# Split projections for batch 1, masks ahead of the scores, and 2 KB load runs in a gated cross-attention layer

## Chip, cores and metric
The kernel runs on all 8 cores of one Trainium2 chip. Each core computes two of the sixteen batches by itself; nothing is exchanged. The metric is the time of one execution in microseconds on the device, for the slowest core. Lower is better.

## What is computed
A Flamingo-style layer: gated cross-attention, then a gated feed-forward part with a router and LoRA experts. Cut to what matters (16 batches, 256 tokens, width 256, 16 heads of 16):

```
n  = layernorm(x)
q, k, v = n @ wq.T, ctx @ wk.T, ctx @ wv.T          # per batch 256x256 @ 256x256
s  = q k^T / 4, causal;  a = softmax(s);  o = (a v) @ wo.T
x  = x + tanh(g_xattn) * o
n2 = layernorm(x)
scores = softmax(n2 @ gate_w.T + gate_b); top 2 of 8 experts
for each chosen e: h = relu(n2 @ wi.T + bi + (n2 @ A[e].T) @ B[e].T); out += gate * (h @ wo2.T + bo)
x  = x + tanh(g_ffn) * out
```

## The kernel before, in words
Raw semaphores order everything. TensorE's order is written out by hand in `STEPS`; a step is one entry such as ("k", 0) (key projection of batch 0), ("v", b, t) (half of a value projection), ("xT", b) (transposes of the normalized x), ("S", n) (scores of group n: four heads, each in a 32-row slot; groups 0 to 3 are batch 0, 4 to 7 batch 1), ("mT", n) (transposes of the row maxima), ("ST", n) (the transposed scores, with the maxima subtracted by a one-row product), ("AV", n) (probabilities times values), ("oT", b, t), ("nT", b), ("wo", b) (back to rows, normalized, output projection), ("x2T", b), ("lga", b) (router and LoRA's first product), ("aT", b), and per pair of feed-forward chunks ("base", b, i), ("up1", b, i), ("up2", b, i), ("down", b, i). `place_fills` gives each step its PSUM banks: S and ST rotate through three pairs of banks, each holding half a group; most others alternate between banks 6 and 7. Before a step writes a bank, `wait_free` waits until the engine that reads the previous content has taken it.

ScalarE, VectorE and GpSimd have orders of their own, also written by hand. ScalarE evacuates xT, k (two copies, one for each half of a slot), q, v, the transposed maxima (`rows`) and AV (`sums`), and does the exponentials (`exps`), the casts to the high part (`split_wi`, `split_ab`) and later the ReLUs. VectorE does the layer norms, the maxima of the scores (`group_max`), the division by the sums, the residual, the router and the low parts. GpSimd does the power of the layer norm (`rstd`), the causal select on the probabilities (`causal_probs`) and the splitting of wi, wb and w2.

The feed-forward products are done in split form already: each fp32 operand is held as a high part of type fp32r and a low part (the rest), and a product is hi*hi + hi*lo + lo*hi (`products`, with `ALL_PARTS`). The projections q, k, v and wo use plain fp32 matmuls (`project`). In `scores`, the scores are written first and the causal mask is added last, as a bf16 product of the identity with the mask (L368), for the two diagonal blocks of each head.

Loads: SP's queue (q1) issues context of batch 0, x of batch 0, wq, x of batch 1, wo, wi, w2 and five small ones; ScalarE's queue (q10) issues wk, wv, context of batch 1, ab and wb. A partition holds rows p and p + 128, so that runs of x and of the 256x256 weights are 1 KB. TensorE runs 16 warm-up products on zeros ahead of its first step.

Of the kernel before, what the change touches and what calls it, by code (L numbers as in the profile page):

```python
# [14 lines left out]
P = 128  # L15
# [20 lines left out]
ROW_SLOTS = 2  # L36
# [24 lines left out]
    ("down", 0, 3), ("down", 1, 0), ("down", 1, 1), ("down", 1, 2), ("down", 1, 3),  # L61
# [7 lines left out]
def fills_of(step):  # L69

    kind = step[0]
    if kind in ("S", "ST"):
        return [(kind, step[1], half) for half in range(2)]
    if kind == "v":
# [44 lines left out]
WHERE, NUMBER, TAKING, BEFORE = place_fills()  # L119
ALL_PARTS = ((0, 0), (0, 1), (1, 0))  # L120
# [14 lines left out]
def flamingo_layer(nc, x, ctxT, g_xattn, g_ffn, wqT, wkT, wvT, woT, wiT, bi, w2T, bo, abT, bT, gate_b, out):  # L135
    with ExitStack() as ctx:
# [6 lines left out]
        def pair(name, n, cols):  # L143
# [8 lines left out]
        wi, w2 = pair("wi", DK, FF), pair("w2", CHUNKS, D)  # L152
        ab_in, wb_in = sb("ab_in", [P, DK, NAB]), sb("wb_in", [P, 1, FF])
# [59 lines left out]
            sem(n) for n in ("zeros_set", "maxima_clear", "consts", "pool_step", "own_half_set"))  # L213
        ab_hi, wi_hi, wb_hi, w2_hi = (sem(n) for n in ("ab_hi", "wi_hi", "wb_hi", "w2_hi"))
# [56 lines left out]
        x_rows = x.rearrange("(b t p) d -> b p t d", p=P, t=T)  # L271
        out_rows = out.rearrange("(b t p) d -> b p t d", p=P, t=T)
        c_cols = ctxT.rearrange("(n p) (b t) -> b p n t", p=P, b=NB)

        def by_rows(w):
            return w.rearrange("(n p) c -> p n c", p=P)

# [26 lines left out]
        def _(pe):  # L304
# [39 lines left out]
            def scores(n):  # L344
# [11 lines left out]
                for t in (1, 0):  # L356
                    for j in range(SLOTS):
                        fill = ("S", n, j // 2)
                        if t == 1 and j % 2 == 0:
                            wait_free(pe, fill)  # L360
                        rows = slice(SLOT * j, SLOT * (j + 1))
                        dst = score_banks(fill)[:, j % 2, P:EDGE] if t == 1 else score_banks(fill)[:, j % 2, 0:P]
                        mm(dst, q[rows, m, t * P:(t + 1) * P], k[rows, m, 0:(t + 1) * P], start=(t == 1), stop=False,  # L363
                           skip_group_check=True)
                for j in range(SLOTS):
                    fill = ("S", n, j // 2)
                    edge = score_banks(fill)[:, j % 2, :].rearrange("p (n w) -> p n w", w=P)[:, 0:3:2, :]
                    last = mm(edge, ident_b[:], causal[:].to_broadcast([P, T, P]), start=False, stop=True, skip_group_check=True)  # L368
                    if j % 2 == 1:
                        last.then_inc(full_sem(fill), 1)  # L370
# [26 lines left out]
            def step(s):  # L397
                kind = s[0]
                if kind == "S":
                    scores(s[1])  # L400
                    return
                if kind == "ST":
# [6 lines left out]
                if kind == "v":  # L409
                    t, fill = s[2], ("v", b)  # L410
                    ps = ps_of(fill)
                    if t == 0:
# [20 lines left out]
                if kind == "k":  # L433
# [10 lines left out]
                elif kind in ("xT", "x2T"):  # L444
                    for t in range(T):
                        pe.wait_ge(xn_ready if kind == "xT" else xn2_ready, T * b + t + 1)
                        for m in range(DK):
                            last = nc.tensor.transpose(ps[:, m * SEQ + t * P:m * SEQ + (t + 1) * P],  # L448
                                                       xn[:, T * b + t, m * P:(m + 1) * P], ident[:])
# [19 lines left out]
                elif kind == "oT":  # L469
                    t = s[2]  # L470
                    by_head = ps.rearrange("p (m j a c) -> p m a j c", m=DK, j=SLOTS, a=PER_SLOT)
                    for g in range(GROUPS):
                        if t == 0:
                            wait_taken(pe, ("AV", GROUPS * b + g))
                        last = nc.tensor.transpose(by_head[:, g // PER_SLOT, g % PER_SLOT], raw[b][:, g, t * P:(t + 1) * P],  # L475
# [42 lines left out]
        def _(act):  # L518
# [15 lines left out]
            def xT_rows(b):  # L534
                evacuate(("xT", b), xT[b][:], halves(ps_of(("xT", b))))
# [81 lines left out]
            act.dma_start(wk[:], by_rows(wkT)).then_inc(wk_loaded, 16)  # L617
            act.dma_start(wv[:], by_rows(wvT)).then_inc(wv_loaded, 16)
# [13 lines left out]
            xT_rows(1)  # L632
            exps(0)
# [381 lines left out]
```

## Time and profile before
| | |
|---|---|
| time, three runs | 103.47, 112.68, 113.49 us (median 112.68) |
| profiled execution, its own time | 103.4 us |
| its span on the slowest core (core 3) | 101.7 us |
| spans of the eight cores | 98.9 to 101.7 us |
| TensorE clock granted, mean | 0.996 to 1.000 of full speed |
| TensorE matmuls busy | 95.1 us, 93% |
| VectorE / ScalarE / GpSimd busy | 53.9 / 43.7 / 33.7 us |
| moved by DMA | 5.67 MB |

The span is from the first to the last instruction on a core; the execution's time has 1.7 us more around it. Busy is the sum of an engine's instruction times. TensorE's matmuls overlap each other, so a record's duration (0.38 us for a 256-column fp32 one) is longer than the distance between two of them. The chain that ended last gives distances, since it follows who released whom.

### The profile page before, as it was taken

How to read it: one execution, taken by the hardware profiler on the slowest of the kernel's cores; microseconds unless marked ns; L12 is line 12 of the kernel's file. 1: busy time of each engine (PE TensorE's matmuls, PEld its weight loads, DVE VectorE, ACT ScalarE, POOL GpSimd, SP SyncE). 2: the span in 40 equal slices, each digit the busy share in tenths (PEclk: the TensorE clock that was granted, in tenths of full speed). 3: DMA queues.
4: the chain of work that ended last, by engine and by line, in shares of the span. 5: the costliest groups of instructions: out<-in, count | busy, mean ns of one | idle time of the engine just before them, and what ended most of it. 6: DMA issues, size and time to landing. Idle time of an engine off the chain costs nothing.

```text
span 101.7 us, 2353 instructions; the slowest of 8 cores (98.9 to 101.7 us)
## 1 busy us (share of the span) xinstructions
PE 95.1 (93%) x936; PEld 79.0 (78%) x936; DVE 53.9 (53%) x169; ACT 43.7 (43%) x89; POOL 33.7 (33%) x65
## 2 busy tenths in 40 slices
PE   5996769999999999999999999999999999999990
PEld 1336467677878767878767989899999999999980
DVE  4002650860716018688942554346795397798921
ACT  0220047459374871532399114413730628645400
POOL 6400220009996569999189600002000000000000
PEclk9999999999999999999999999999999999999999
DMA  0979999711000000000000000000000000000113
GB/s 9 182 201 313 298 325 338 237 24 47 0 0 6 0 0 10 3 0 0 6 0 3 6 0 0 0 0 0 0 6 0 0 0 6 0 0 0 57 46 106
DMA packets 5227, 5.67 MB, mean 56 GB/s; under 512 B 864, under 2 KB 4832, under 8 KB 5216
## 3 DMA queue, kind: packets, MB, share of 16 engines
q1 hardware_dynamic: 3984, 4.07, 13.4%
q10 hardware_dynamic: 1232, 1.45, 5.0%
q8 instruction: 7, 0.11, 0.4%
q14 instruction: 4, 0.03, 0.1%
HBM read 5.00 MB, written 0.52 MB: 54 GB/s over the span
## 4 chain that ended last, share of the span: by engine, by line
PE 84%; DMA 8%; DVE 3%; issue 1%; POOL 1%; ACT 1%; SPq 0%
PE psum L310 26%; PE psum L320 12%; PE psum L337 11%; PE psum L363 8%; DMA xin<-in_x 8%; PE psum L385 7%; PE psum L467 6%; PE psum L368 4%; PE psum L448 2%; PE psum L455 2%; PE psum L475 2%; PE psum L393 2%; PE psum L497 1%; PE psum L481 1%; DVE stats L700 1%
## 5 line engine op out<-in xcount | busy, mean ns | idle before, releaser
L895 POOL TENSOR_SCALAR_AFFINE_SELECT scratch<-scratch 128x256 f32<-128x256 f32 x32 | 11.9, 411 | 11.7 <-ACT scratch L554 11.7
L720 DVE TENSOR_REDUCE maxima<-psum 128x2 f32<-128x256 f32 x16 | 6.7, 421 | 16.2 <-PE psum L368 16.2
L554 ACT ACTIVATE scratch<-psum 128x768 f32<-128x768 f32 x16 | 12.1, 809 | 4.5 <-PE psum L393 4.4
L721 DVE TENSOR_REDUCE maxima<-psum 128x2 f32<-128x512 f32 x16 | 10.9, 683 | 0.0
L931 POOL TENSOR_TENSOR norm<-norm,minus_half 128x2 f32<-128x2 f32 x4 | 2.8, 694 | 23.8 <-DVE norm L705 23.8
L602 ACT ACTIVATE scratch<-psum,bi_sb 128x256 f32<-128x256 f32 x16 | 6.5, 473 | 7.5 <-PE psum L310 6.7
L310 PE MATMUL psum<-x2T_hi,wi_hi 128*128 128x256 f32 x32 | 9.4, 293 | 0.0
L310 PE MATMUL psum<-aT_hi,wb_hi 128*128 128x256 f32 x32 | 9.3, 291 | 0.0
L310 PE MATMUL psum<-x2T_hi,wi_lo 128*128 128x256 f32 x32 | 9.0, 282 | 0.0
L310 PE MATMUL psum<-aT_hi,wb_lo 128*128 128x256 f32 x32 | 9.0, 282 | 0.0
L310 PE MATMUL psum<-x2T_lo,wi_hi 128*128 128x256 f32 x32 | 9.0, 281 | 0.0
L337 PE MATMUL psum<-w_hi,h_hi 128*128 128x256 f32 x32 | 9.0, 281 | 0.0
L337 PE MATMUL psum<-w_lo,h_hi 128*128 128x256 f32 x32 | 9.0, 281 | 0.0
L310 PE MATMUL psum<-aT_lo,wb_hi 128*128 128x256 f32 x32 | 9.0, 281 | 0.0
L337 PE MATMUL psum<-w_hi,h_lo 128*128 128x256 f32 x32 | 9.0, 280 | 0.0
L363 PE MATMUL psum<-k,q 32*128 32x256 f32 (+1 forms) x128 | 8.9, 349 | 0.0
L363 PEld LDWEIGHTS psum<-k,q 32*128 32x128 f32 x128 | 6.8, 184 | 2.5 <-issue 1.6
L385 PE MATMUL psum<-q,k 32*128 32x128 f32 (+1 forms) x128 | 8.6, 349 | 0.0
L614 ACT ACTIVATE h_hi<-scratch,bi_sb 128x256 fp32r<-128x256 f32 x16 | 7.2, 503 | 3.2 <-PE psum L337 3.2
L385 PEld LDWEIGHTS psum<-q,k 32*128 32x128 f32 x128 | 6.5, 184 | 2.3 <-issue 1.8
L815 DVE SCALAR_TENSOR_TENSOR h_lo<-scratch,bi_sb,h_hi 128x256 fp32r<-128x256 f32 x16 | 7.0, 480 | 1.1 <-ACT h_hi L614 1.0
L512 PE MATMUL psum<-zeros 128*128 128x512 bf16 x16 | 6.2, 573 | 1.3 <-DVE zeros L826 1.3
(104 smaller groups left out, 212.1 us busy)
## 6 DMA issues: line engine op xcount, KB each, us to landing
wi_in<-in_wiT SPq DMA_DIRECT2D x2, 512.0 KB, 13.2
w_in<-in_w2T SPq DMA_DIRECT2D x1, 1024.0 KB, 15.1
xin<-in_x SPq DMA_DIRECT2D x2, 256.0 KB, 9.1
wb_in<-in_bT ACTq DMA_DIRECT2D x1, 512.0 KB, 12.3
out<-x SPq DMA_DIRECT2D x4, 128.0 KB, 1.7
wk<-in_wkT ACTq DMA_DIRECT2D x1, 256.0 KB, 7.6
cin<-in_ctxT SPq DMA_DIRECT2D x1, 256.0 KB, 7.2
wv<-in_wvT ACTq DMA_DIRECT2D x1, 256.0 KB, 8.5
```

What stands on the lines that cost most here:

```text
L310: last = mm(dst, lhs[a](i), rhs[b](i), start=first, stop=True, skip_group_check=True)
L320: last = mm(dst, lhs(i), rhs(i), start=first and i == 0, stop=True, skip_group_check=True)
L337: last = mm(result(b, t), a[:, slot, t * P:(t + 1) * P], w2[w][:, c, :], start=(c == 0 and k == 0 and t < banks), stop=True, skip_group_ch ...
L363: mm(dst, q[rows, m, t * P:(t + 1) * P], k[rows, m, 0:(t + 1) * P], start=(t == 1), stop=False, skip_group_check=True)
L385: mm(dst, k[rows, m, kt * P:(kt + 1) * P], q[rows, m, kt * P:SEQ], start=(kt == 0), stop=False, skip_group_check=True)
L554: nc.scalar.activation(probs[:, n % PROB_SLOTS, 2 * half:2 * half + 2, :], score_banks(fill)[:, :, 0:EDGE], ACT.Exp, scale=SCALE).then_inc ...
L602: last = nc.scalar.activation(relu1[:, n % HSLOTS, j, :], ps_of(fill)[:, j * SEQ:(j + 1) * SEQ], ACT.Relu, bias=bi_sb[:, c:c + 1])
L614: nc.scalar.activation(h_hi[:, slots_of(n).start + j, :], hidden[:, n % HSLOTS, j, :], ACT.Identity, bias=bi_sb[:, c:c + 1]).then_inc(h_hi ...
L720: v.tensor_reduce(maxima[n % 2][:, 0, at], ps[:, :, 0:P], AX.X, ALU.max, negate=True)
L721: v.tensor_reduce(maxima[n % 2][:, 1, at], ps[:, :, P:EDGE], AX.X, ALU.max, negate=True).then_inc(taken_sem(fill), 1)
L815: v.scalar_tensor_tensor(out=h_lo[:, slots_of(n).start + j, :], in0=hidden[:, n % HSLOTS, j, :], scalar=bi_sb[:, c:c + 1], in1=h_hi[:, slo ...
L895: p_.affine_select(out=blk, in_=blk, pattern=[[0, T], [1, P]], compare_op=ALU.is_ge, fill=0.0, base=0, channel_multiplier=-1).then_inc(mas ...
```

## The change
- **Split projections.** k, v and q of batch 1 are done with `products`, three fp32r matmuls for each fp32 matmul. For that wq, wk, wv, the context of batch 1 and xT of batch 1 are split: ScalarE casts the high part, VectorE subtracts for the low part. Batch 0's projections and wo stay as they were.
- **Masks first.** A new step ("mask", n) writes the mask products with start=True and takes over the wait for the banks; the scores are then added with start=False, and the last score product signals the bank full.
- **2 KB runs.** x, wq, wk and wv are laid out with rows 2p and 2p + 1 on partition p, so that one run is 2 KB. The context's rows are paired likewise, but its runs stay 1 KB. The transposes of xT read and write with a step of two elements (`pairs_of`) so that the contraction order agrees; those of oT read with a step of two. The load of wq moves from SP's queue to ScalarE's, behind wv and ahead of batch 1's context.
- **Orders.** All four written orders change, and there are three `max_row` buffers instead of two.

```
-ROW_SLOTS = 2
+ROW_SLOTS = 3
 STEPS = [
-    ("k", 0), ("v", 0, 0), ("xT", 0), ("q", 0), ("v", 0, 1), ("S", 0), ("xT", 1), ("S", 1), ("mT", 0), ("ST", 0), ("mT", 1),
-    ("k", 1), ("S", 2), ("v", 1, 0), ("ST", 1), ("v", 1, 1), ("S", 3), ("mT", 2), ("AV", 0), ("ST", 2), ("mT", 3), ("q", 1),
...
+    ("k", 0), ("v", 0, 0), ("v", 0, 1), ("xT", 0), ("q", 0), ("mask", 0), ("xT", 1), ("S", 0), ("k", 1), ("mask", 1),
+    ("S", 1), ("mT", 0), ("ST", 0), ("mT", 1), ("mask", 2), ("S", 2), ("q", 1), ("ST", 1), ("v", 1, 0), ("mask", 3),
+    ("S", 3), ("mT", 2), ("v", 1, 1), ("mask", 4), ("S", 4), ("AV", 0), ("mT", 3), ("ST", 2), ("AV", 1), ("ST", 3),
...
-        x_rows = x.rearrange("(b t p) d -> b p t d", p=P, t=T)
-        c_cols = ctxT.rearrange("(n p) (b t) -> b p n t", p=P, b=NB)
+        x_rows = x.rearrange("(b p t) d -> b p t d", p=P, t=T)
+        c_cols = ctxT.rearrange("(p n) (b t) -> b p n t", p=P, b=NB)
+        def pairs_of(a):
+            return a.rearrange("p (q n) -> p n q", n=T)
...
-            sp.dma_start(wq[:], by_rows(wqT)).then_inc(wq_loaded, 16)
...
-                        mm(dst, q[rows, m, t * P:(t + 1) * P], k[rows, m, 0:(t + 1) * P], start=(t == 1), stop=False,
-                           skip_group_check=True)
+                        last = mm(dst, q[rows, m, t * P:(t + 1) * P], k[rows, m, 0:(t + 1) * P], start=False, stop=True,
+                                  skip_group_check=True)
+                        if t == 0 and j % 2 == 1:
+                            last.then_inc(full_sem(fill), 1)
+            def masks(n):
                 for j in range(SLOTS):
                     fill = ("S", n, j // 2)
+                    if j % 2 == 0:
+                        wait_free(pe, fill)
                     edge = score_banks(fill)[:, j % 2, :].rearrange("p (n w) -> p n w", w=P)[:, 0:3:2, :]
-                    last = mm(edge, ident_b[:], causal[:].to_broadcast([P, T, P]), start=False, stop=True, skip_group_check=True)
+                    mm(edge, ident_b[:], causal[:].to_broadcast([P, T, P]), start=True, stop=False, skip_group_check=True)
...
+                if kind == "k" and b == 1:
+                    pe.wait_ge(proj_split[K], 1)
+                    pe.wait_ge(c1_split, 1)
+                    for m in range(DK):
+                        last = products(ps[:, m * SEQ:(m + 1) * SEQ], cols(wk_r, m * P, P), cols(c1, 0, SEQ), DK, m == 0)
...
+                                last = nc.tensor.transpose(pairs_of(ps[:, m * SEQ:(m + 1) * SEQ])[:, t, :],
+                                                           pairs_of(xn[:, T * b + t, :])[:, m, :], ident[:])
...
+            def split_c1():
+                act.wait_ge(c_loaded[1], 16)
+                copy(c1[0][:], cin[:, :, SEQ:2 * SEQ]).then_inc(c1_hi, 1)
+            def split_proj(i):
+                act.wait_ge((wq_loaded, wk_loaded, wv_loaded)[i], 16)
+                copy((wq_r, wk_r, wv_r)[i][0][:], (wq, wk, wv)[i][:]).then_inc(proj_hi[i], 1)
...
-            act.dma_start(wk[:], by_rows(wkT)).then_inc(wk_loaded, 16)
-            act.dma_start(wv[:], by_rows(wvT)).then_inc(wv_loaded, 16)
+            act.dma_start(wk[:], by_pairs(wkT)).then_inc(wk_loaded, 16)
+            act.dma_start(wv[:], by_pairs(wvT)).then_inc(wv_loaded, 16)
+            act.dma_start(wq[:], by_pairs(wqT)).then_inc(wq_loaded, 16)
             act.dma_start(cin[:, :, SEQ:2 * SEQ], c_cols[1]).then_inc(c_loaded[1], 16)
...
             xT_rows(0)
+            values(0)
+            split_proj(K)
+            split_c1()
             keys(0, 0)
             queries(0)
-            values(0)
+            xT_rows(1)
             keys(0, 1)
-            split_ab()
+            split_proj(V)
+            keys(1, 0)
             split_wi(0)
             split_wi(1)
             rows(0)
-            xT_rows(1)
+            split_proj(Q)
+            keys(1, 1)
             exps(0)
...
+            proj_low(K)
+            c1_low()
+            xT1_lo_rows()
             group_max(0)
             group_max(1)
+            proj_low(V)
+            proj_low(Q)
             group_max(2)
...
             rstd(1)
-            causal_probs(0)
-            ab_low()
             w2_high(0)
-            w2_high(1)
-            w2_high(2)
-            wi_low(0)
             wb_high(0)
             wb_high(1)
+            causal_probs(0)
+            wi_low(0)
+            causal_probs(1)
             wb_low(0)
...
```

## Rows read from the trace of the kernel before
**Rows 1.** The page: busy time of engines, share of the span, instructions.
```profile
PE 95.1 (93%) x936; PEld 79.0 (78%) x936; DVE 53.9 (53%) x169; ACT 43.7 (43%) x89; POOL 33.7 (33%) x65
```
**Rows 2.** The chain that ended last, core 3: start us, us, what.
```profile
1.30 8.16 DMA xin<-in_x
...
12.02 0.78 PE psum L448 x4
...
13.55 2.83 PE psum L320 x12
16.38 0.86 PE psum L363 x16
17.25 0.54 PE psum L368 x4
17.79 0.44 PE psum L448 x4
18.23 1.46 PE psum L363 x14
...
20.05 0.43 DVE maxima L720
...
21.13 0.50 PE psum L385 x4
...
22.60 1.73 PE psum L320 x8
```
**Rows 3.** The same chain on core 1, the fastest core.
```profile
core 1 of [0, 1, 2, 3, 4, 5, 6, 7], span 98.9 us
...
10.70 2.83 PE psum L320 x12
```
**Rows 4.** The chain on core 3, from 27 us on.
```profile
27.81 1.06 PE psum L320 x4
...
45.49 1.24 PE psum L363 x14
...
62.77 1.43 PE psum L310 x12
```
**Rows 5.** Groups of instructions by shape, ScalarE and VectorE: busy us, mean ns | idle.
```profile
L531 ACT ACTIVATE k<-psum,own_half 128x512 f32<-128x512 f32 x4 | 2.6, 692 | 0.0
L520 ACT ACTIVATE wi_hi<-wi_in 128x512 fp32r<-128x512 f32 x4 | 2.4, 638 | 0.0
```
```profile
L721 DVE TENSOR_REDUCE maxima<-psum 128x2 f32<-128x512 f32 x16 | 10.9, 683 | 0.0
...
L745 DVE TENSOR_TENSOR x2T_lo<-psum,x2T_hi 128x512 fp32r<-128x512 f32 x2 | 1.4, 692 | 2.4 <-ACT x2T_hi L520 2.4
```
**Rows 6.** The timeline: start us, us, instruction, in brackets idle before and releaser.
```profile
8.48 1.97 PE L320 MATMUL psum<-cin,wk 128*128 128x256 f32 x8 [1.05 <-DMA wk<-in_wkT]
...
14.34 0.73 DVE L708 TENSOR_SCALAR xn<-xin,moments,norm 128x256 f32<-128x256 f32 x2 [0.81 <-POOL norm L931]
```
**Rows 7.** DMA issues, SP's and ScalarE's context: KB, us from issue to landing.
```profile
cin<-in_ctxT SPq DMA_DIRECT2D x1, 256.0 KB, 7.2
...
cin<-in_ctxT ACTq DMA_DIRECT2D x1, 256.0 KB, 9.7
```
**Rows 8.** DMA from 3 to 7, 7 to 10, and queues from 10 to 12 us.
```profile
DMA packets 735, 0.71 MB, mean 178 GB/s; under 512 B 38, under 2 KB 735, under 8 KB 735
```
```profile
DMA packets 998, 0.95 MB, mean 318 GB/s; under 512 B 56, under 2 KB 992, under 8 KB 998
```
```profile
q10 hardware_dynamic: 276, 0.32, 47.9%
q1 hardware_dynamic: 283, 0.27, 47.7%
```
**Rows 9.** Busy us of PE, PEld, DVE, ACT, POOL from 15 to 25 us.
```profile
15.00:25.00 10.00, 9.95 (x103) 7.51 (x101) 3.98 (x9) 6.76 (x14) 1.89 (x5) 1.00 0.53 172
```

More of the change, by code:

```diff
@@ L51 @@
 STEPS = [
[9 rows of a table removed]
-    ("down", 0, 3), ("down", 1, 0), ("down", 1, 1), ("down", 1, 2), ("down", 1, 3),
[10 rows of a table added]
+    ("down", 0, 3), ("up2", 1, 3), ("down", 1, 0), ("down", 1, 1), ("down", 1, 2), ("down", 1, 3),
 ]
@@ L73, in fills_of @@
         return [(kind, step[1], half) for half in range(2)]
+    if kind == "mask":
+        return [("S", step[1], half) for half in range(2)]
     if kind == "v":
@@ L119 @@
 WHERE, NUMBER, TAKING, BEFORE = place_fills()
+Q, K, V = range(3)
 ALL_PARTS = ((0, 0), (0, 1), (1, 0))
@@ L152, in flamingo_layer @@
         wi, w2 = pair("wi", DK, FF), pair("w2", CHUNKS, D)
+        wq_r, wk_r, wv_r = (pair(n, DK, D) for n in ("wq_r", "wk_r", "wv_r"))
+        c1 = pair("c1", DK, SEQ)
+        xT1 = pair("xT1", DK, SEQ)
         ab_in, wb_in = sb("ab_in", [P, DK, NAB]), sb("wb_in", [P, 1, FF])
@@ L213, in flamingo_layer @@
             sem(n) for n in ("zeros_set", "maxima_clear", "consts", "pool_step", "own_half_set"))
+        c1_hi, xT1_hi, proj_hi = sem("c1_hi"), sem("xT1_hi"), [sem(f"proj_hi{i}") for i in range(3)]
+        c1_split, proj_split = sem("c1_split"), [sem(f"proj_split{i}") for i in range(3)]
         ab_hi, wi_hi, wb_hi, w2_hi = (sem(n) for n in ("ab_hi", "wi_hi", "wb_hi", "w2_hi"))
@@ L401, in step @@
                     return
+                if kind == "mask":
+                    masks(s[1])
+                    return
                 if kind == "ST":
@@ L411, in step @@
                     ps = ps_of(fill)
+                    if b == 1:
+                        if t == 0:
+                            wait_free(pe, fill)
+                            pe.wait_ge(proj_split[V], 1)
+                            pe.wait_ge(c1_split, 1)
+                        last = products(ps[:, t * D:(t + 1) * D], cols(c1, t * P, P), cols(wv_r, 0, D), DK, t == 0)
+                        if t == T - 1:
+                            last.then_inc(full_sem(fill), 1)
+                        return
                     if t == 0:
@@ L432, in step @@
                     wait_free(pe, s)
-                if kind == "k":
+                if kind == "k" and b == 1:
+                    pe.wait_ge(proj_split[K], 1)
+                    pe.wait_ge(c1_split, 1)
+                    for m in range(DK):
+                        last = products(ps[:, m * SEQ:(m + 1) * SEQ], cols(wk_r, m * P, P), cols(c1, 0, SEQ), DK, m == 0)
+                elif kind == "q" and b == 1:
+                    pe.wait_ge(proj_split[Q], 1)
+                    wait_taken(pe, ("xT", b))
+                    for m in range(DK):
+                        last = products(ps[:, m * SEQ:(m + 1) * SEQ], cols(wq_r, m * P, P), cols(xT1, 0, SEQ), DK, m == 0)
+                elif kind == "k":
                     pe.wait_ge(wk_loaded, 16)
@@ L447, in step @@
                         for m in range(DK):
-                            last = nc.tensor.transpose(ps[:, m * SEQ + t * P:m * SEQ + (t + 1) * P],
-                                                       xn[:, T * b + t, m * P:(m + 1) * P], ident[:])
+                            if kind == "xT":
+                                last = nc.tensor.transpose(pairs_of(ps[:, m * SEQ:(m + 1) * SEQ])[:, t, :],
+                                                           pairs_of(xn[:, T * b + t, :])[:, m, :], ident[:])
+                            else:
+                                last = nc.tensor.transpose(ps[:, m * SEQ + t * P:m * SEQ + (t + 1) * P],
+                                                           xn[:, T * b + t, m * P:(m + 1) * P], ident[:])
                 elif kind == "mT":
@@ L474, in step @@
                             wait_taken(pe, ("AV", GROUPS * b + g))
-                        last = nc.tensor.transpose(by_head[:, g // PER_SLOT, g % PER_SLOT], raw[b][:, g, t * P:(t + 1) * P],
+                        last = nc.tensor.transpose(by_head[:, g // PER_SLOT, g % PER_SLOT], pairs_of(raw[b][:, g, :])[:, t, :],
                                                    ident[:].rearrange("p (j c) -> p j c", j=SLOTS))
@@ L534, in xT_rows @@
             def xT_rows(b):
-                evacuate(("xT", b), xT[b][:], halves(ps_of(("xT", b))))
+                if b == 0:
+                    evacuate(("xT", b), xT[b][:], halves(ps_of(("xT", b))))
+                else:
+                    wait_full(act, ("xT", b))
+                    copy(xT1[0][:], halves(ps_of(("xT", b)))).then_inc(xT1_hi, 1)
             def queries(b):
@@ L631, in _ @@
             rows(0)
-            xT_rows(1)
+            split_proj(Q)
+            keys(1, 1)
             exps(0)
+            split_wi(2)
             rows(1)
-            split_wi(2)
-            keys(1, 0)
-            keys(1, 1)
+            queries(1)
+            exps(1)
+            split_ab()
+            values(1)
+            gate_tanh()
+            rows(2)
             split_wi(3)
-            exps(1)
-            values(1)
-            rows(2)
+            rows(3)
             sums(0)
-            rows(3)
             exps(2)
-            queries(1)
+            sums(1)
             exps(3)
-            sums(1)
-            gate_tanh()
+            rows(4)
             sums(2)
-            rows(4)
             sums(3)
@@ L656, in _ @@
             exps(5)
+            rows(7)
             sums(4)
-            rows(7)
             exps(6)
@@ L740, in residual, with xT1_lo_rows, c1_low, proj_low @@
                 wait_taken(dve, fill)
+            def xT1_lo_rows():
+                fill = ("xT", 1)
+                dve.wait_ge(xT1_hi, 1)
+                v.tensor_tensor(xT1[1][:], halves(ps_of(fill)), xT1[0][:], ALU.subtract).then_inc(taken_sem(fill), 1)
+            def c1_low():
+                dve.wait_ge(c1_hi, 1)
+                v.tensor_tensor(c1[1][:], cin[:, :, SEQ:2 * SEQ], c1[0][:], ALU.subtract).then_inc(c1_split, 1)
+            def proj_low(i):
+                dve.wait_ge(proj_hi[i], 1)
+                v.tensor_tensor((wq_r, wk_r, wv_r)[i][1][:], (wq, wk, wv)[i][:], (wq_r, wk_r, wv_r)[i][0][:],
+                                ALU.subtract).then_inc(proj_split[i], 1)
             def x2T_lo_rows(b):
```

48 lines of the change are left out of this document (24 added, 24 removed), and 14 rows, old and new, of the table STEPS.

## The prediction
> **What bounds the kernel now.** I first read the engines' shares: TensorE (PE) is busy for 93% of the span, VectorE for 53% [rows 1]. Then I read the chain that ended last, in order of time, on the slowest core. It has three parts. Up to 12.02 us it waits for x of batch 0, which lands at 9.46 us (1.30 + 8.16), and for its layer norm. From 12.02 to 13.55 it is four transposes and their evacuation. From 13.55 us it is almost nothing but TensorE [rows 2]. Comparing cores shows how rigid that last part is: on core 3 the query projection of batch 0 starts at 13.55 and the span ends at 101.7, so 88.15 us follow; on core 1 it starts at 10.70 and the span is 98.9, so 88.2 us follow [rows 2, 3]. The time is therefore: when q of batch 0 may start on the worst core, plus TensorE's work, plus TensorE's stalls. The profiled execution took 103.4 us with a span of 101.7, so 1.7 us lie outside and I keep them. The median of the three runs shown is 112.68, but one of them is 103.47; I forecast against 103.4, for an execution like the profiled one.
>
> Where does TensorE stall after 13.55? The second score group needs 1.46 us for what the first did in 0.86, then the chain goes over VectorE's maxima (20.05 until TensorE resumes at 21.13) [rows 2]. Later the second half of the values takes 1.06 us where half a projection is 0.87, and scores take up to 1.24 us instead of 0.86 [rows 2, 4]. In the feed-forward part rows follow at an even pace (12 products in 1.43 us, 0.12 each) [rows 4], with no stall worth a step.
>
> **Part 1: batch 1's projections as three products.** One fp32 matmul shows as two instructions: a whole projection of four fp32 matmuls is 8 records and 1.73 us [rows 2], so 0.43 us for each matmul. The split form replaces each by three fp32r products, at 1.43/12 = 0.12 us [rows 4], or 0.36. A projection goes from 1.73 to 1.43: 0.3 us saved, three times (k, v, q of batch 1), **-0.9 us**, all on TensorE and therefore on the path.
> The split costs elsewhere. ScalarE gets four casts of 128x512 from SBUF at 0.64 us (three weights, one context), 2.6 us; VectorE gets five subtractions at 0.69 us (the nearest row subtracts from PSUM), 3.5 us [rows 5]. Both engines have room over the span, but not at 13 to 24 us, so I walk through that stretch below.
>
> **Part 2: the order at the start.** Today TensorE does k and half of v, then sits until the layer norm is ready at 12.02; k starts at 8.48, released by the load of wk [rows 6]. The change puts the second half of v there too: k and v are 3.5 us, so the transposes start at 8.48 + 3.5 = 12.0. That is when they start now, so this half (0.87 us) has become free. In its old place, between q and the first scores, now stand the first masks (0.54) and batch 1's transposes (0.44), which today come after the scores [rows 2].
> Who delays the first scores? On ScalarE, queries(0) now stands behind values(0), the cast of wk, the cast of the context and keys(0,0). The evacuation of xT ends just ahead of q's start, at 13.4. From there stand 0.60 (an evacuation of a whole bank, a little under a cast) + 0.64 + 0.64 + 0.69 = 2.57, so queries(0) starts at 16.0 and ends at 16.6 [rows 2, 5]. TensorE's q, masks and transposes end at 13.55 + 1.73 + 0.98 = 16.3. The scores start at 16.6, where today it is 16.38, but with 0.98 us of later work done: **-0.75 us**.
>
> **Part 3: masks first, k(1) earlier.** The masks' number and cost stay; they only come ahead of their scores. What counts is what stands beside VectorE's maxima. VectorE ends batch 1's norm at 15.07 [rows 6], then two subtractions (to 16.5), then xT1's, which waits for ScalarE's copy until 17.2 and ends at 17.9. Maxima 0 run from there to 19.9 (two pairs of 0.43 and 0.68 with some overlap, near 2 us) [rows 2, 5]; today they begin at nearly the same time. TensorE meanwhile does scores 0 to 17.5, k(1) to 18.9, masks 1 and scores 1 to 20.3, so the 0.6 us of today's second score group is filled. The transposed scores 0 need a bank that the first half of maxima 1 frees, at about 21.15, as now (21.13). They end near 22.3 and the second transposed maxima at 22.65. Today TensorE begins k(1) at 22.60 and ends it at 24.33 [rows 2]; then it is done already, so TensorE is 1.7 us ahead. Of these, 0.3 are k(1)'s products and 0.75 part 2; **-0.65 us** are filled stalls.
> Behind it the third masks wait for the bank that the first exponentials free, to about 23.1: a new stall, **+0.35 us**; today k(1) covered it. The stall of 0.2 in the second half of v(1) goes, **-0.2 us**. Later scores lose 0.2 to 0.4 us three times today (row 45.49 is the longest) [rows 4]; masks now wait for the same banks, so I leave them as they are, with a bound of -0.8 if all go and +0.8 if they double. ScalarE's queue is the risk: by my walk it is busy without a gap from 13.4 to about 24, and wk's, wv's and wq's casts stand ahead of rows(0) and keys(1,1). GpSimd is full from 25 us on, and AV 3 and AV 4 meet their causal selects within 0.3 us. A third max_row buffer adds no work. In the feed-forward part the total of TensorE's work is the same and nothing stalls now, so its new order can give nothing: 0 to +0.5, I take 0.
>
> **Part 4: the loads.** They set when k and the norm start. wk, wv, wq and x go in half as many packets of 2 KB; context stays at 1 KB. wq leaves SP's queue, so x of batch 1 moves up there by 256 KB, and on ScalarE's queue wq stands ahead of batch 1's context. That context lands today 9.7 us after its issue; 256 KB more at 318 GB/s are 0.8 us, so 12.4 us, and ScalarE first waits for it at 14.65: covered by 2 us [rows 7, 8]. wq is third in its queue before and after, and q needs it only at 13.5 us: no cost.
> How do the queues share the engines? From 10 to 12 us q1 moved 283 packets and q10 276, with different bytes [rows 8]: packets alternate, whatever their size. Then the first context (256 packets of 1 KB) shares with wk and wv at twice the bytes per packet, and some 250 KB more go ahead of it and of x. At 318 GB/s that is 0.8 us, at the 178 GB/s of the first stretch 1.4 us. Today it lands 7.2 us after an issue at 0.8, at 8.0, and k starts at 8.48 [rows 6, 7], so k would start 0.4 to 1.0 us later. If instead packets, not bytes, limit that first stretch (178 GB/s, far under what follows [rows 8]), x has a quarter fewer packets ahead of it and k may start 0.4 us earlier. I take **+0.2 us**, nearer the even trade, and keep -0.4 to +1.0.
> The Trainium skill (DMA: Bandwidth & Descriptors, Specifications) puts line rate at transfers of 512 B and more, so doubling 1 KB would win nothing; by it this term would be zero without the sharing.
>
> **Sum.** -0.9 - 0.75 - 0.65 + 0.35 - 0.2 + 0.2 = -1.95; with the walk's rounding I write -2.0. 103.4 - 2.0 = **101.4 us**, on a span of 99.7.
>
> **Rivals.**
> (A) The context is late: packets alternate and bytes bind, k(0) starts 1 us later or more. Then 101.4 + 0.8 = 102.2, up to 102.6. For it speaks the packet count of rows 8, against it that wk and x need fewer packets. Chance 0.2.
> (B) The transposes slow down. Batch 0's and 1's xT now write every second column of PSUM. Four contiguous ones take 0.44 us [rows 2]; if each took twice as long, eight cost 0.9 us: 102.3. No row has such a stride. A 128-column transpose already takes 0.11 us, about what 256 columns of a product take, which leaves room. Chance 0.08. The Trainium skill (SBUF — State Buffer, Door 1: The DMA port swizzle) says that PSUM access which isn't contiguous slows matmuls significantly; no row here shows it.
> (C) Slower than before: ScalarE becomes the bound from 13 us on. It is busy for 6.76 us of the ten from 15 to 25 [rows 9]; with 2.6 us of casts that would be 9.4. If its queue runs late, each pair of exponentials holds its banks longer, and TensorE stalls once per score group. At 0.4 us in each of the eight groups that is 3.2, and 101.4 + 3.2 = 104.6. It decides from 0.25 us a group on (2.0 us in all). Against it: the first cast falls beside q's projection, where ScalarE only waits today, and casts of wi and ab that lie in that stretch now are moved behind it. Chance 0.08.
> (D) More stalls go than I filled: the later three (0.8) go too and packets bind at the start (-0.6 against my term). 100.0. For it speaks that the new order keeps a block of 128-row work beside every wait. Chance 0.22.
> (E) The forecast, 100.7 to 101.9. Chance 0.42.
>
> **How the numbers follow.** Two per cent of 103.4 is 2.07, so 101.33 is the border of what a measurement can tell; it runs through my likeliest case. Faster by over 2%: all of D and a little over half of E, 0.46. Slower by over 2% means above 105.5, so the upper half of C, 0.04. Within 2%: 0.50. The range reaches down to D's 99.7 and up past A and B to 103.0; outside stay most of C and D's lower tail.
>
> **What the next profile would show.** Part 1 is right if the split projections of batch 1 take 1.43 us each. Part 2: the first xT transposes follow v without a gap and S(0) starts 3.0 to 3.1 us after q. Part 3: k(1) lies beside maxima 0, and TensorE still resumes the transposed scores at the first half of maxima 1. Part 4: packets from 3 to 7 us, and which load releases k. The rigid remainder, from q's start to the end of the span, should shrink from 88.15 to about 86. The forecast is wrong if q's start on the slowest core moves by more than 1 us either way, or if ScalarE's queue shows as the releaser of TensorE's waits.

## The result, and the profile after
The first timing of the changed kernel gave 112.58 us (median of 4 runs, 112.38 to 114.57), the kernel before 108.08 (median of 4, 103.32 to 113.49). The ratio was 1.093, 95% interval 1.066 to 1.121: slower, and outside the forecast range. This number can only be understood with the granted clock beside it. In every execution of the changed kernel that is on record from this timing (six), at least two cores ran TensorE at 0.82 to 0.83 of full clock. Of the four executions of the kernel before, two took 112.68 and 113.49 us, the other two 103.3 and 103.5; their clocks aren't on record. These are the cores' rows of the changed kernel's profiled execution (span, mean clock):

```profile
core 3: 99.5 us, clock 0.999
core 4: 110.7 us, clock 0.832
core 5: 110.4 us, clock 0.832
core 6: 99.2 us, clock 1.000
```
And this is core 4 by stretches (busy us of PE, PEld, DVE, ACT, POOL, then the granted clock, DMA share, GB/s):

```profile
10.00:11.00 1.00, 0.46 (x3) 0.06 (x1) 0.41 (x2) 0.00 (x0) 0.56 (x1) 1.00 0.99 268
11.00:12.00 1.00, 0.84 (x4) 0.62 (x4) 0.99 (x4) 0.06 (x1) 0.00 (x0) 0.94 1.00 337
12.00:13.00 1.00, 0.32 (x1) 0.34 (x2) 0.42 (x3) 1.00 (x3) 0.45 (x1) 0.81 0.94 275
13.00:100.00 87.00, 86.58 (x854) 74.43 (x853) 47.92 (x138) 41.97 (x87) 30.09 (x52) 0.81 0.09 26
```
From just before 12 us the clock stands at 0.81 to the end, which is neither half nor full clock; it falls ahead of q of batch 0, and cores 4 and 5 take 11 us longer than the others. Six cores of the same execution kept 0.998 or more, and theirs are the spans that say what the change does: 99.2 to 100.4 us, where the kernel before had 98.9 to 101.7.

Timed again the changed kernel took 102.13 us (12 runs), the kernel before 103.32: ratio 0.988 [0.984, 0.992]. A third timing, on another chip, gave 101.75 against 103.30, 0.987 [0.982, 0.992]. (Here and below a time is the median of all executions, while a ratio leaves the slow ones out.) So the change makes the kernel 1.2 to 1.3% faster where the clock stays up, which is below the 2% that the forecast took as the border of a difference. The forecast was 101.4.

The chain that ended last on core 3, at full clock, answers to [rows 2] and [rows 4] (start us, us, what):

```profile
11.27 0.48 PE psum L490 x4
...
12.52 1.97 PE psum L335 x8
14.48 0.44 PE psum L388 x4
14.92 0.48 PE psum L490 x4
15.40 0.86 PE psum L376 x16
16.26 1.62 PE psum L325 x12
17.88 0.45 PE psum L388 x4
18.34 0.88 PE psum L376 x14
...
19.23 0.42 DVE maxima L782
...
20.31 0.50 PE psum L403 x4
...
21.41 0.82 ACT scratch L603
...
22.27 0.39 PE psum L388 x2
...
26.19 0.91 PE psum L325 x6
...
28.79 0.71 PE psum L325 x6
...
35.16 0.82 ACT scratch L603
...
36.03 0.39 PE psum L388 x2
...
42.53 0.43 DVE maxima L782
...
43.61 0.39 PE psum L388 x2
...
44.87 1.92 PE psum L335 x8
```
L335 is the fp32 projection, L325 the product of parts, L388 a mask, L490 xT, L376 the scores, L403 the transposed ones. The transposes follow v without a gap (so on cores 0, 3 and 5; the others wait 0.5 to 1.0 us for the layer norm), q starts at 12.52, the scores 2.9 us later, k(1) lies beside maxima 0, and the transposed scores resume behind the first half of maxima 1: the prediction's walk. Further down are three places where the chain leaves TensorE between the halves of a group's masks: at 21.41 and 35.16 for the exponentials, at 42.53 for the maxima. The first is the new wait that the prediction priced at 0.35 us; the two others it had left at the size of the old ones.

Below, the **remainder** is a core's span less its start of q of batch 0, read on cores at full clock. Before it was 88.15 to 88.39 us; in the changed kernel 86.9 to 87.1, so about 1.3 less. The forecast was 86, about 2.15 less.

### The profile page after: what moved, and what is told of

The parts are those of the page before. It is cut to its first block, busy times and chain, and to the rows that moved or that the text cites. A ratio compares the mean times of both kernels' runs of the same rounds, so it can differ in the third digit from the quotient of the medians.

```text
span 110.7 us, 2385 instructions; the slowest of 8 cores (99.2 to 110.7 us)
## 1 busy us (share of the span) xinstructions
PE 104.8 (95%) x948; PEld 88.2 (80%) x948; DVE 57.0 (51%) x174; ACT 46.2 (42%) x93; POOL 33.9 (31%) x65
## 4 chain that ended last, share of the span: by engine, by line
PE 85%; DMA 6%; ACT 2%; DVE 2%; POOL 1%; issue 1%; SPq 1%; ACTq 0%
PE psum L325 31%; PE psum L352 12%; PE psum L403 8%; PE psum L376 7%; PE psum L512 6%; PE psum L335 6%; DMA xin<-in_x 6%; PE psum L388 4%; PE psum L500 2%; PE psum L520 2%; PE psum L411 2%; ACT scratch L603 1%; PE psum L490 1%; PE psum L542 1%; PE psum L493 1%; PE psum L526 1%
## 5 line engine op out<-in xcount | busy, mean ns | idle before, releaser
L325 PE MATMUL psum<-aT_hi,wb_hi 128*128 128x256 f32 x32 | 10.2, 318 | 0.0
L325 PE MATMUL psum<-x2T_hi,wi_hi 128*128 128x256 f32 x32 | 10.1, 315 | 0.0
L403 PE MATMUL psum<-q,k 32*128 32x128 f32 (+1 forms) x128 | 9.9, 397 | 0.0
L325 PE MATMUL psum<-aT_lo,wb_hi 128*128 128x256 f32 x32 | 9.8, 305 | 0.0
L325 PE MATMUL psum<-x2T_lo,wi_hi 128*128 128x256 f32 x32 | 9.8, 305 | 0.0
L325 PE MATMUL psum<-x2T_hi,wi_lo 128*128 128x256 f32 x32 | 9.8, 305 | 0.0
L325 PE MATMUL psum<-aT_hi,wb_lo 128*128 128x256 f32 x32 | 9.8, 305 | 0.0
L403 PEld LDWEIGHTS psum<-q,k 32*128 32x128 f32 x128 | 7.4, 214 | 2.3 <-issue 1.5
L376 PE MATMUL psum<-k,q 32*128 32x128 f32 (+1 forms) x128 | 8.8, 395 | 0.0
L376 PEld LDWEIGHTS psum<-k,q 32*128 32x128 f32 x128 | 6.6, 214 | 2.3 <-issue 1.9
L512 PE MATMUL psum<-scratch,v_ones 128*32 128x128 f32 (+1 forms) x128 | 7.6, 374 | 0.0
L876 DVE SCALAR_TENSOR_TENSOR scratch<-psum,minus_bi,scratch 128x256 f32<-128x256 f32 x16 | 6.8, 477 | 1.4 <-PE psum L325 1.3
```

The source lines that it names most:

```text
L325: last = mm(dst, lhs[a](i), rhs[b](i), start=first, stop=True, skip_group_check=True)
L376: last = mm(dst, q[rows, m, t * P:(t + 1) * P], k[rows, m, 0:(t + 1) * P], start=False, stop=True, skip_group_check=True)
L403: mm(dst, k[rows, m, kt * P:(kt + 1) * P], q[rows, m, kt * P:SEQ], start=(kt == 0), stop=False, skip_group_check=True)
L512: last = mm(ps[SLOT * j:SLOT * (j + 1), kt * P:SEQ], v_ones[:, v0:v0 + SLOT], src, start=(kt == 0), stop=(kt == 1), skip_group_check=True)
L876: last = v.scalar_tensor_tensor(out=hidden[:, n % HSLOTS, j, :], in0=ps_of(fill)[:, j * SEQ:(j + 1) * SEQ], scalar=minus_bi[:, c:c + 1], i ...
```

## The experiments
All are timed beside the kernel before, in four sessions, each on one chip.

**The changed kernel again.**


> The changed kernel unaltered, timed again beside the kernel before, to see what its 112.6 us are made of. Theory T1 (the change did what was forecast, and the whole excess is the granted clock of some cores): cores whose clock stays at 1.00 show spans of 98.5 to 101 us, cores granted about 0.83 show about 110.5, and no executions lie between; if the low clock comes by chance and not from the change, some of five executions have all eight cores at 1.00 and take about 101 us, as often as the kernel before has. Theory T2 (the change itself draws the low clock): in every execution at least two cores are granted about 0.83 and the time stays at 112 to 114 us, while the kernel before has executions near 103.4. Theory T3 (the change lengthens TensorE's chain by itself): cores at full clock would also be above 102 us.


102.13 us (101.5 to 104.12, 12 runs), ratio 0.988 [0.984, 0.992]. No core at 0.83. In 9 of 12 all cores kept full clock, in the other three one or two cores showed 0.983 and the time was near 104. T1 stands for this chip; T3 falls, since no core at full clock was above 100.8 us.

> The changed kernel unaltered once more, to see whether the clock of about 0.83 on two or more cores that made its first executions 112.4 to 114.6 us belongs to it. Theory T1 (not the change; it comes and goes with the chip): no execution shows it, or the kernel before shows it in the same calls; time 102.1. Theory T2 (the change draws it): it is back in several executions while the kernel before stays at 103.3.


101.75 us (101.28 to 102.13, 6 runs), ratio 0.987 [0.982, 0.992], all cores at full clock. In three of the four later sessions the kernel before had single executions of 108.8, 111.6 and 131.9 us, with clocks of 0.91 and 0.87 on the four cores of one die and 0.67 to 0.86 on all eight. So low clocks come without the change. Whether the change made them likelier in the first timing (6 of 6 executions, against 2 of 4 of the kernel before as far as their times tell) isn't settled: no later run met a clock of 0.83.

**Without the split.** k, v and q of batch 1 by `project`, no casts, no low parts.
```
-                if kind == "k" and b == 1:
...
-                        last = products(ps[:, m * SEQ:(m + 1) * SEQ], cols(wk_r, m * P, P), cols(c1, 0, SEQ), DK, m == 0)
...
-            split_proj(K)
-            split_c1()
...
-            proj_low(K)
-            c1_low()
-            xT1_lo_rows()
```


> The changed kernel with batch 1's projections back to plain fp32 products, and without the casts and subtractions of wq, wk, wv, context and xT; masks, loads and orders as changed. By the forecast's first term cores at full clock get 0.6 to 0.9 us longer than the changed kernel's (99.4 to about 100.2), less what the casts cost. If the split products (denser use of TensorE) draw the low clock, executions with all cores at full clock appear, near 102 us; if the orders or the loads do, two or more cores stay at 0.83 in all executions and the time at 112 to 114.


103.18 us, ratio 1.001 [0.998, 1.004]; remainder 88.0 to 88.4. The split products are worth 1.05 us in the time and 1.2 in the remainder. More telling is the other side: loads, masks and orders together give 0.14 us, within the noise, where the forecast had -0.75 - 0.65 + 0.35 - 0.2 + 0.2 = -1.05. This is k(1) in this kernel's chain (core 5):

```profile
17.06 1.92 PE psum L335 x8
```
It takes 1.92 us directly behind 32-row scores, where it took 1.73 behind a transpose [rows 2]; the products take 1.62 in the same place and, in the feed-forward part, 1.44. The difference of 0.3 is as forecast, both prices are 0.19 higher.

**Loads.** The changed kernel with the old loads (wk, wv, x, out, the context and the transposes go back to rows p and p + 128 as well):
```
+            sp.dma_start(wq[:], by_rows(wqT)).then_inc(wq_loaded, 16)
             sp.dma_start(xin[:, T:2 * T, :], x_rows[1]).then_inc(x_loaded[1], 16)
...
-            act.dma_start(wq[:], by_pairs(wqT)).then_inc(wq_loaded, 16)
```


> The changed kernel with the loads as before: 1 KB runs, wq on SP's queue ahead of x of batch 1, transposes without the step of two. The forecast gave the loads +0.2 us (-0.4 to +1.0) on the slowest core; cores at full clock should spread again as before (98.9 to 101.7), so about 97 to 99.7 here. If the loads let all cores start TensorE's work closer together and that draws the low clock, executions with all eight cores at 1.00 appear, with a time of 101 to 102 us; otherwise it stays at 112 to 114.


102.69 us, ratio 0.995 [0.991, 0.998], 0.56 above the changed kernel. The trace shows what needs the new loads (core 3: the chain, then the timeline):

```profile
2.31 10.79 DMA xin<-in_x
```
```profile
15.73 0.67 PE L494 MATMUL psum<-ident,xn 128*128 128x128 f32 x4 [1.82 <-DVE xn L770]
```
x of batch 1 lands at 13.1 us, and as its transposes now stand ahead of the first scores, TensorE waits 1.8 us for them. That core isn't the slowest, though. On core 7, with 101.2 us, this wait is 0.4 us; it is also late at the start, with k held up for 0.9 us by wk and q starting at 13.76, where the changed kernel's latest start in the same session is 13.04. So the 0.56 us have two sources, x of batch 1 and the first loads, and the run doesn't part them.

The kernel before with only the new loads:


> The kernel before with only the loads of the change (2 KB runs, wq moved to ScalarE's queue, pairing in the transposes). On the slowest core at full clock: 101.7 plus 0.2, with -0.4 to +1.0. If the loads draw the low clock, no execution has all cores at full clock and the time is 112 to 114; if the split products or the orders do, this kernel has executions of 103 to 104 us as often as the kernel before.


106.46 us, ratio 1.033 [1.026, 1.039]: 3.1 us slower. Three to five cores of every execution show less than full clock. Core 3, TensorE's timeline and stretches:

```profile
12.21 0.83 PE L454 MATMUL psum<-ident,xn 128*128 128x128 f32 x4 [2.30 <-DVE xn L718]
13.81 3.75 PE L325 MATMUL psum<-xT,wq 128*128 128x256 f32 x8 [0.78 <-ACT xT L529]
```
```profile
12.00:13.00 1.00, 0.79 (x4) 0.63 (x4) 1.00 (x4) 0.00 (x0) 0.00 (x0) 1.00 0.89 328
13.00:14.00 1.00, 0.22 (x2) 0.22 (x2) 0.55 (x4) 0.93 (x2) 0.30 (x1) 0.52 1.13 300
14.00:19.00 5.00, 5.00 (x12) 3.65 (x12) 0.73 (x2) 0.84 (x2) 0.39 (x1) 0.50 0.98 341
```
k and half of v are done early, x isn't there yet, TensorE idles for 2.3 us and again for 0.8, and from 13 us it is granted 0.50, its lower level of 1.2 GHz, until after 19 us. q takes 3.75 us instead of 1.97. That agrees with the Trainium skill (TensorE: Matmul & The Clock Gate, What's actually happening), by which the slow clock is the resting state and activity lifts it.

The length of the gap alone doesn't decide. Of the same execution, this is q on core 0, behind gaps of 1.51 and 0.78 us, and on core 6, behind 0.88 and 0.78:

```profile
12.18 1.97 PE L325 MATMUL psum<-xT,wq 128*128 128x256 f32 x8 [0.78 <-ACT xT L529]
```
```profile
11.91 3.59 PE L325 MATMUL psum<-xT,wq 128*128 128x256 f32 x8 [0.78 <-ACT xT L529]
```
Cores 0, 1 and 7 kept full clock with first gaps of 1.1 to 1.5 us, cores 4 and 6 lost it with 0.75 and 0.88. So the "1.2 us or more" in the next expectation is no border.

Two kernels test whether the idle stretch is the cause. First, the same with the second half of v ahead of xT:


> The kernel before with the change's loads and with the second half of the values ahead of the transposes. With the loads alone the time was 106.5 us and cores that had sat idle for 1.2 us or more ahead of xT were granted 0.5 of the clock from about 12 us on. Theory C (the idle stretch of TensorE takes the clock): with 0.87 us of the idle time filled most cores keep 1.00 and the time falls to 102.5 to 104.0. Theory L (the loads themselves cost 3 us, the clock is a sideshow): it stays at 106.


103.66 us, ratio 1.004 [1.000, 1.009]; one low core in 4 of 11 executions, none in the rest. Second, with work that nobody needs:
```
+                if s == ("xT", 0):
+                    for _ in range(6):
+                        mm(bank[7], zeros[:, 0:P], zeros[:], start=True, stop=True)
```


> The kernel before with the change's loads (106.5 us) and six products of zeros (512 columns, 0.22 us each, 1.3 us in all) directly ahead of xT of batch 0; they feed nothing. Theory C (TensorE's idle stretch ahead of q loses the clock, and the clock makes up the loss): most cores keep a granted clock of 1.00, and although work was only added the time falls to 103.5 to 104. Theory L (the loads cost by themselves): 106.5 or more.


103.81 us (103.48 to 104.03, 10 runs), ratio 1.007 [1.003, 1.010], and no core below 0.99 in any execution. Adding 1.3 us of needless work took 2.65 us off (106.46 to 103.81, in two sessions whose kernel before agrees within 0.04). Theory C holds in this form: with the idle stretch filled the clock stays. The 0.45 us left over the kernel before lie in the remainder, 88.7 to 89.0.

**v first, alone** (one entry of `STEPS` moved):


> The kernel before with only this: the second half of batch 0's values stands ahead of the transposes of xT. On a core whose k starts 3.5 us ahead of xT the half is free there, but nothing now covers q's evacuation of 0.6 us, so S(0) starts about 2.45 us behind q instead of 2.76: 0.3 us gained. On cores that waited less for xT it is lost again. Time 103.0 by the forecast; 103.3 or more if the slowest core is one that doesn't wait.


103.29 us, ratio 1.003 [1.000, 1.007]. The scores start 2.65 us behind q instead of 2.76, as TensorE now waits for ScalarE's copy of q where the half of v stood. The 0.1 us lasts (the second layer norm's transposes start 38.83 us behind q on core 3, where it was 38.95), but in the remainder, 88.1 to 88.3, and in the time it is too small to tell. The half of v is off the path and next to nothing comes of it alone.

**Masks.** Last, in the changed kernel, and first, in the kernel before (the same edit the other way round). The first of the two:
```
-                    mm(edge, ident_b[:], causal[:].to_broadcast([P, T, P]), start=True, stop=False, skip_group_check=True)
+                    last = mm(edge, ident_b[:], causal[:].to_broadcast([P, T, P]), start=False, stop=True, skip_group_check=True)
+                    if j % 2 == 1:
+                        last.then_inc(full_sem(fill), 1)
```


> The changed kernel, but the mask products come behind each group's scores as before (start=True on the scores); split products, loads and orders as changed. The forecast priced the move of the masks itself at nothing, so the time should be that of the changed kernel, 102.1 us, within 0.3. The rival that explains the missing gain: entering whole-array work right behind the 32-row score products costs 0.1 to 0.2 us each time, and masks first moves this price from the bf16 masks to the costlier step behind. Then this kernel is faster by up to 0.8 us. If it is slower by over 0.3 us, masks first earns something by beginning ahead of q's evacuation, 0.44 us of it in group 0.


101.89 us, ratio 0.991 [0.987, 0.994]; remainder 87.0 to 87.1, the changed kernel's. In the new order the place of the masks is worth nothing. The trace shows why. These are k(1), the scores of groups 2 and 5, and wo in the chain of core 5:

```profile
17.43 1.43 PE psum L325 x12
...
22.63 1.42 PE psum L378 x14
...
36.42 1.47 PE psum L378 x14
...
45.91 1.73 PE psum L335 x8
```
With masks between them and the scores, k(1) and wo cost 0.19 us less than in the changed kernel, 1.43 and 1.73. The scores take it back: groups 2 to 7 take 1.64 us more than 0.87 each, where it was 0.81 in the kernel before.


> The kernel before with only this: each group's mask products stand directly ahead of its scores. By the forecast no change, 103.3 us within 0.3. By the rival (the price of leaving the 32-row form falls on the costlier next step) slower by 0.3 to 0.8 us.


103.65 us, ratio 1.007 [1.003, 1.011]; remainder 88.6 to 89.0 on the cores at full clock, 0.5 worse. In the old order it costs.

**Do the waits at the masks hold the missing gain?** AV of group 2 moved ahead of masks 5, then q(1) ahead of masks 2:
```
-    ("mT", 4), ("mask", 5), ("S", 5), ("AV", 2), ("AV", 3), ...
+    ... ("mT", 4), ("AV", 2), ("mask", 5), ("S", 5), ("AV", 3), ...
```


> The changed kernel with AV of group 2 ahead of the masks of group 5 instead of behind the scores. In the changed kernel TensorE waits 0.4 us there, between the halves of the masks, for the bank that the exponentials of group 3 free. Theory W (the missing gain sits in such new waits): 0.3 to 0.4 us less behind q's start, 101.7 us against 102.1. Rival: the wait goes to the causal select of group 2 or the next bank, and nothing changes.


102.60 us, ratio 0.993 [0.990, 0.997]; remainder 87.6 to 87.7, 0.65 worse. Chain of core 6:

```profile
33.88 0.82 ACT scratch L602
34.77 1.49 POOL scratch L975 x4
...
36.40 0.86 PE psum L511 x16
```
AV 2 (L511) now waits for GpSimd's causal select, and the chain leaves TensorE from 33.88 to 36.40 for it. In the second kernel VectorE's low part of wq moves ahead of wv's as well:
```
-    ... ("mT", 1), ("mask", 2), ("S", 2), ("q", 1), ("ST", 1), ...
+    ... ("mT", 1), ("q", 1), ("mask", 2), ("S", 2), ("ST", 1), ...
...
+            proj_low(Q)
             proj_low(V)
-            proj_low(Q)
```


> The changed kernel with q of batch 1 ahead of the masks of group 2, and on VectorE the low part of wq ahead of wv's. In the changed kernel TensorE waits 0.4 us between the halves of these masks for the bank that the first exponentials free; here q's products (1.62 us) lie over that wait. Theory W (new waits at the masks took the gain): 0.4 us less behind q's start, 101.7 us against 102.1. Rival: as with AV of group 2, whatever is put there meets a wait of its own (wq's low part, or later maxima), and nothing or a loss follows.


103.24 us, ratio 0.999 [0.995, 1.003]; remainder 87.9 to 88.3, 1.1 worse. Chain of core 4:

```profile
22.30 0.34 issue
22.64 1.67 PE psum L325 x12
...
24.77 0.88 PE psum L376 x14
25.73 0.42 DVE maxima L782
26.16 0.61 DVE maxima L783
26.81 0.50 PE psum L403 x4
```
q covers the wait for the exponentials, but first waits itself, and between scores 2 and the transposed scores 1 nothing stands any more: the chain runs over VectorE's maxima for 1.1 us, in which TensorE idles for 0.8. The wait only moved, twice. Theory W, in the form that moving one block into a wait at the masks gains its length, falls for these two blocks.

**Pairing on the host.** The rows of wq, wk and wv are reordered in memory before the kernel starts, and x, the context and out likewise; no transpose steps any more.
```
-        c_cols = ctxT.rearrange("(p n) (b t) -> b p n t", p=P, b=NB)
+        c_cols = ctxT.rearrange("(b p n) t -> b p n t", p=P, b=NB)
...
+    def paired(w):
+        return lay(np.asarray(w).reshape(DK, P, -1).transpose(1, 0, 2).reshape(D, -1))
```


> The changed kernel with the pairing done in the layout of the arrays in memory: token t*128+p and feature n*128+p lie at partition p again, runs of x, weights and now also context are 2 KB, and no transpose reads or writes with a step of two. In the changed kernel eight transposes of raw take 1.16 us against 1.02 before, their weight loads 0.20 against 0.14 us. Expected: 0.35 us less behind q's start. The context's longer runs let k and v begin earlier; where x doesn't follow, more cores sit idle ahead of xT. Time 101.7 if only the first, 103 to 104 if low clocks follow.


101.29 us (101.12 to 101.59, 4 runs), ratio 0.982 [0.975, 0.988]; remainder 86.65 to 86.85. This is the fastest kernel of the study. Behind q's start it gains a quarter of a microsecond, and that comes from the transposes. The weight loads of raw without and with the step of two, from the two kernels with v first:

```profile
L475 PEld LDWEIGHTS psum<-ident,raw 128*128 128x128 f32 x16 | 1.8, 141 | 0.1
```
```profile
L484 PEld LDWEIGHTS psum<-ident,raw 128*128 128x128 f32 x16 | 2.1, 208 | 0.1
```
and eight of these transposes in the chains of their core 5:

```profile
40.80 1.02 PE psum L475 x8
```
```profile
40.37 1.16 PE psum L484 x8
```
Both together:


> The same with the host's layout of arrays (101.3 us alone). If both effects add, 86.3 us follow q's start and the time is 100.9; if the wait only moves, 101.3.


102.86 us, ratio 0.994 [0.990, 0.999]: q ahead costs as much here.

## Why the prediction was wrong
**The step that put the first timing outside the range** is the base of the sum: "I forecast against 103.4, for an execution like the profiled one". Two of the three timings of the kernel before that lay on the table were 112.68 and 113.49 us, and the sum had no term for what they showed, nor the rivals a case. The changed kernel's 112.4 to 114.6 us are 10 us and more above what its cores at full clock give (spans of at most 100.4, with 1.7 around them), and the granted clock of 0.81 to 0.83 is what its slow cores have and its other cores haven't. Why the clock was low there stays open.

Judged at full clock, the times (102.1 and 101.75) lie in the range; of the forecast gain of 2.0 us, 1.2 to 1.55 came. That the range holds them is partly luck: all but the split gave 0.14 us instead of 1.05, and the range's upper part was there for other rivals. By the steps:
- **Part 1, -0.9:** held for equal places: 1.05 us in the time, and 5.77 - 4.86 = 0.91 us in the chains for k, v and q of batch 1 without and with the split. Against the kernel before only 0.53 is left (5.39 - 4.86), as k and q moved to places directly behind scores, where each costs 0.19 more. ScalarE's 2.6 us and VectorE's 3.5 us were hidden.
- **Part 2, -0.75:** came, with 0.9: on core 3 the scores start 2.88 us behind q instead of 2.83, with 0.98 us of masks and xT(1) done. Alone, v first gave 0.1.
- **Part 3, -0.65 + 0.35 - 0.2, is the step that failed among the terms,** with its premise that "the masks' number and cost stay" and that the later waits can be left as they are. Its first half held. At the start of masks 2 TensorE was ahead by 10.78 - 9.10 = 1.68 us relative to q's start, against 1.7 forecast (24.33 - 13.55 for the kernel before, k(1) included, and 21.62 - 12.52 after). From there it should have gained another 0.45, to 2.15. Instead it lost 0.5: at the second layer norm's transposes it was 38.95 - 37.77 = 1.18 ahead, and 1.17 at the end. The new wait isn't to blame, with 0.43 us against 0.35. Nor did the later waits grow in the changed kernel. Before, they were these and the 1.24 of [rows 4], 0.81 us over three times 0.87:

```profile
36.28 1.08 PE psum L363 x12
38.69 1.10 PE psum L363 x12
```
  Now they are 0.50 and 0.32 us between the halves of masks 5 and 7. What went wrong is in two other places. The "stall" of 0.2 in v wasn't one that goes: the half of v behind transposed scores takes 0.91 us, the other 0.71, so the 0.2 stayed, at another half. And q(1) and wo now stand directly behind scores at 1.62 and 1.92 us, 0.19 more each. These three make 0.58 of the missing 0.97 us; the new wait's excess and the slower transposes make another 0.2, and the rest isn't located.
  TensorE's own prices are still not the whole cause. With the masks last they are gone, and the scores' waits grow until the remainder is the same. Moving AV 2 or q(1) into a wait made it worse. So in the three kernels tried, what was taken off TensorE in this stretch, or moved into one of its waits, came back as a wait somewhere else. That VectorE's, ScalarE's and GpSimd's steps between scores and AV bound this stretch as a loop is argued from that, not shown by itself.
- **Part 4, +0.2:** the load term depends on the order that it stands in. The context did become the last load ahead of k (core 3 when timed again: wk 3.7 us, context 5.7 us after issue), but k there started at the end of the warm-up products, and the cores of this kernel's three profiles on which k waited for the context waited 0.2 us. The latest start of q on a core at full clock was 13.44, 13.04 and 12.97 us in these profiles, where it was 13.55: not later. In the new order the old loads cost 0.56 us. In the old order the new loads cost 3.1 us: 2.65 through an idle TensorE and its clock, and some 0.45 in the remainder. Six of eight cores of the kernel before already idled 0.2 to 0.7 us ahead of xT, so a gap that grows with an earlier k was in sight.
- **Rival A** did not come, as q's start shows.
- **Rival B** was real in size 0.25 to 0.35 us, mostly at another place: the weight load of the stepped operand takes 0.21 us instead of 0.14. Transposes that only read with the step cost 1.16 us for eight instead of 1.02; xT's, which also write with it, 0.48 for four instead of 0.44. So the step in PSUM adds nothing visible; a kernel with this step alone wasn't run. The Trainium skill (SBUF — State Buffer, Door 1: The DMA port swizzle) lets fp32 reads step within a line of 16 bytes at no cost; for these weight loads the measurement says otherwise, and decides.
- **Rival C** did not come in size: ScalarE's exponentials release TensorE's waits at two groups, with 0.6 us of idle time in all. But the prediction's own sign of being wrong, ScalarE as the releaser of TensorE's waits, did show. **Rival D** did not come.

## What to carry to other kernels
Read what stands in TensorE's idle stretches before bringing a load forward: work done earlier can leave a longer gap, and a gap ahead of the critical product can be paid a second time in clock. Where the chain hops between engines inside a stretch, a block moved into one wait leaves another open where it stood, so price a new order by all its waits, and each block by what stands ahead of it, not by the first wait alone. Time a change at full clock on every core, or compare the cores that have it, and when the timings before the change already disagree by 9%, find out why before forecasting against one of them.

## What the runs showed of the hardware
- After 2.3 us without work and 0.8 more, TensorE was granted half of its clock for more than 5 us. Of the same execution two cores lost half of the clock behind first gaps of 0.75 and 0.88 us, while one kept it all behind 1.51. Six products of zeros in the gap kept TensorE at full clock in all of 10 executions.
- In one execution two cores of one die ran at 0.81 from 12 us to the end while the other six kept 0.998 or more.
- A 128x128 fp32 weight load with a step of two elements takes 0.21 us instead of 0.14.
- Behind 32-row scores the second whole-array product starts 0.23 us after the first instead of 0.12, and the block takes 0.19 us longer in all, as k(1) on core 3 of the changed kernel:

```profile
16.19 0.38 PE L325 MATMUL psum<-c_hi,wk_r_hi 128*128 128x256 f32 x1
16.42 0.28 PE L325 MATMUL psum<-c_lo,wk_r_hi 128*128 128x256 f32 x1
16.53 0.28 PE L325 MATMUL psum<-c_hi,wk_r_lo 128*128 128x256 f32 x1
```
